# Transposes, a projection and a gate product laid on 64-row tiles of TensorE, with new orders and banks

## What was changed

Transposes of 128 rows become two of 64 rows each (`flip_halves`), on the two row halves of the array, which write to two banks. Keys and queries of one sequence become one product of 64 rows by 128 columns of weights, so that the two sequences use the two row halves. The gate's products alternate between the halves. The products of `inverses` and `window_spread` are split into two of 64 columns, and `window_weights` transposes 63 rows in place of 128. The normalised rows and their transposes get padded layouts for this. ScalarE copies keys and queries out of PSUM in four pieces, where VectorE did it in one. The order of all engines, the lags and the banks are set anew.

```diff
-        key_w = sb("key_w", [128, 128])
-        qry_w = sb("qry_w", [128, 128])
+        kq_w = sb("kq_w", [128, 2, C])
...
+            def flip_halves(out, of):
+
+                for t in range(2):
+                    rows = slice(64 * t, 64 * t + 64)
+                    last = nc.tensor.transpose(out[:, t, :], of[rows, :], ident[rows, rows])
+                return last
...
             def gate(p):
                 free("gate", p)
                 until_drained(pe, "n2st", p)
-                for q in range(4):
-                    last = mm(bank_of("gate")[0:HALF, EXPERTS * q:EXPERTS * q + EXPERTS], n2st[0:C, p % 2, ln_cols(q)],
-                              g_w[:, :], start=True, stop=True)
+                for b in range(2):
+                    for half in range(2):
+                        rows = slice(64 * half, 64 * half + 64)
+                        last = mm(banks_of("gate")[0:HALF, half, EXPERTS * b:EXPERTS * b + EXPERTS],
+                                  n2st[rows, p % 2, b, half, 0:HALF], g_w[rows, :], start=True, stop=True)
...
                 for qt in range(4):
-                    last = flip(bank_of("et")[0:96, QUARTER * qt:QUARTER * qt + 128],
-                                sn[:, qt, :, :].rearrange("p n m -> p (n m)"))
+                    last = nc.tensor.transpose(bank_of("et")[0:96, QUARTER * qt:QUARTER * (qt + 1)],
+                                               sn[0:QUARTER, qt, :, :].rearrange("p n m -> p (n m)"),
+                                               ident[0:QUARTER, 0:QUARTER])
...
-                        last = mm(bank_of("rp")[:, (2 * b + lt) * 128:(2 * b + lt + 1) * 128], spread[:, b, lt, :],
-                                  hi_half(wt[:, w0:w0 + 128]), start=True, stop=True)
+                        for c in (slice(0, 64), slice(64, 128)):
+                            last = mm(bank_of("rp")[c, (2 * b + lt) * 128:(2 * b + lt + 1) * 128],
+                                      spread[:, b, lt, c], hi_half(wt[:, w0:w0 + 128]), start=True, stop=True)
...
                 for half in range(2):
-                    last = flip(bank_of("hn")[0:HALF, 128 * half:128 * half + 128],
-                                ht[:, p % 3, half * HALF:(half + 1) * HALF])
+                    last = flip_halves(banks_of("hn")[0:HALF, :, C * half:C * half + C],
+                                       ht[:, p % 3, half * HALF:(half + 1) * HALF])
...
-                mm(bank_of("kq")[:, 0:LENGTH], key_w[:, :], xt[:, p % 2, 0:LENGTH], start=True, stop=True)
-                mm(bank_of("kq")[:, LENGTH:2 * LENGTH], qry_w[:, :], xt[:, p % 2, WIN // 2:WIN // 2 + LENGTH],
-                   start=True, stop=True).then_inc(filled["kq"], 1)
+                for b in range(2):
+                    rows = slice(64 * b, 64 * b + 64)
+                    last = mm(banks_of("kq")[:, b, 0:LENGTH], kq_w[rows, :, :].rearrange("p k u -> p (k u)"),
+                              xt[rows, p % 2, :], start=True, stop=True)
+                last.then_inc(filled["kq"], 1)
...
                 for hp in range(HP):
-                    last = mm(banks_of(f"rb{b}")[:, hp // 2, TOKENS * (hp % 2):TOKENS * (hp % 2) + TOKENS],
-                              pick[:, HP * b + hp, :], hi_half(rden[:, :]), start=True, stop=True)
+                    for c in (slice(0, 64), slice(64, 128)):
+                        last = mm(banks_of(f"rb{b}")[c, hp // 2, TOKENS * (hp % 2):TOKENS * (hp % 2) + TOKENS],
+                                  pick[:, HP * b + hp, c], hi_half(rden[:, :]), start=True, stop=True)
...
                 for half in range(2):
-                    last = flip(bank_of("h2n")[0:HALF, 128 * half:128 * half + 128],
-                                h2t[:, half * HALF:(half + 1) * HALF])
+                    last = flip_halves(banks_of("h2n")[0:HALF, :, C * half:C * half + C],
+                                       h2t[:, half * HALF:(half + 1) * HALF])
...
-                for q in range(4):
-                    last = flip(bank_of("n2st")[:, ln_cols(q)], n2[:, q, :])
+                for b in range(2):
+                    for half in range(2):
+                        at = 64 * (2 * b + half)
+                        last = flip_halves(banks_of("n2st")[:, :, at:at + 64], n2[:, 2 * half + b, :])
...
                     for ep in range(EP):
-                        last = flip(banks_of(f"yn{half}")[0:HALF, b, 128 * ep:128 * ep + 128],
-                                    yt[:, ep, ln_cols(2 * half + b)])
+                        at = C * (EP * b + ep)
+                        last = flip_halves(banks_of(f"yn{half}")[0:HALF, :, at:at + C],
+                                           yt[:, ep, ln_cols(2 * half + b)])
...
+            def keys_queries(p):
+                hold(act, t_summed, p)
+                until_filled(act, "kq", p)
+                for k, first in ((0, 0), (1, WIN // 2)):
+                    for b in range(2):
+                        last = nc.scalar.activation(kq[64 * b:64 * b + 64, k, 0:LENGTH - first],
+                                                    banks_of("kq")[64 * k:64 * k + 64, b, first:LENGTH], ACT.Copy)
+                last.then_inc(drained["kq"], 1)
```

More of the change, by code:

```diff
@@ L46, with use @@
 TURNS = PAIRS + 6
+MAP_BANKS = [b for b in range(8) if b - BANK["kq"] not in (0, 1)][:5]
+PRODUCT_BANKS = [b for b in range(8) if b - BANK["kq"] not in (0, 1) and b - BANK["hn"] not in (0, 1)]
 def bank_users():
     last, before = {}, {}
+    def use(step, p, banks):
+        before[step, p] = list(dict.fromkeys(last[b] for b in banks if b in last))
+        for b in banks:
+            last[b] = (step, p)
     for turn in range(TURNS):
@@ L55, in bank_users @@
             if 0 <= p < PAIRS:
[L56 to L60, removed]
+                use(step, p, range(bank, bank + banks))
+                if p == 0 and step == "kq":
+                    use("maps", 0, MAP_BANKS)
+                if p == 0 and step == "hn":
+                    use("products", 0, PRODUCT_BANKS[:4])
     return before
@@ L173, in banks_of, with token_rows @@
             return psum[:, BANK[step]:BANK[step] + 2, :]
+        def token_rows(step):
+            return banks_of(step)[0:HALF, :, 0:2 * C].rearrange("p b (half c) -> p half b c", half=2)
         def cst(name, rows=128):
@@ L219, in audio_tower @@
         block = ctx.enter_context(nc.Block())
-        EARLY_LOADS, LATE_LOADS, FIRST_LOADS = 10, 8, 5
-        spare = [b for b in range(8) if b not in (BANK["kq"], BANK["hn"])]
+        EARLY_LOADS, LATE_LOADS, FIRST_LOADS = 10, 9, 5
         def stage(turn, lag, step, *what):
@@ L231, in _ @@
             sp.dma_start(const[:, :], io["const"][:, 0:CONST_KEPT]).then_inc(first_loaded, 16)
+            for k, name in enumerate(("W_key", "W_qry")):
+                for b in range(2):
+                    sp.dma_start(kq_w[64 * b:64 * b + 64, k, :], io[name]).then_inc(first_loaded, 16)
             sp.wait_ge(zeroed, 1)
[L233 to L236, removed]
             def set_up():
@@ L271, in _ @@
             for turn in range(TURNS):
+                stage(turn, 1, load_rows)
+                if turn == 1:
+                    set_up()
+                stage(turn, 4, denominators)
                 stage(turn, 0, load_columns)
[L273 to L277, removed]
+                stage(turn, 3, maxima)
                 stage(turn, 6, store)
@@ L293, in expert_sum @@
                 until_drained(pool, f"yn{half}", p)
-                q = yw[:, half]
-                for width in (4, 2, 1):
+                link(nc.gpsimd.tensor_tensor(yw[:, half, 0], yw[:, half, 0], yw[:, half, 1], ALU.add))
+                q = yw[:, half, 0]
+                for width in (2, 1):
                     link(nc.gpsimd.tensor_tensor(q[:, :, 0:width, :], q[:, :, 0:width, :],
@@ L357, in h2_rows @@
                 until_filled(act, "h2n", p)
-                nc.scalar.activation(h2[:, p % 3, :, :].rearrange("p q c -> p (q c)"),
-                                     bank_of("h2n")[0:HALF, 0:4 * C], ACT.Copy).then_inc(drained["h2n"], 1)
+                nc.scalar.activation(h2[:, p % 3, :, :].rearrange("p (half b) c -> p half b c", half=2),
+                                     token_rows("h2n"), ACT.Copy).then_inc(drained["h2n"], 1)
             def norm1_cols(p):
@@ L363, in norm1_cols @@
                 until_filled(act, "nst", p)
-                nc.scalar.activation(nst[:, p % 2, :], bank_of("nst")[:, 0:PAIR], ACT.Copy
+                nc.scalar.activation(nst[:, p % 2].rearrange("p b half (t r) -> p (b half) t r", t=2),
+                                     banks_of("nst")[:, :, 0:256].rearrange("p t (q r) -> p q t r", r=64), ACT.Copy
                                      ).then_inc(drained["nst"], 1)
@@ L369, in norm2_cols @@
                 until_filled(act, "n2st", p)
-                nc.scalar.activation(n2st[:, p % 2, :], bank_of("n2st")[:, 0:PAIR], ACT.Copy
```

(165 more changed lines are left out.)

197 lines of the change are left out of this document (55 added, 142 removed), and 18 rows, old and new, of the table PE_STEPS.

## The computation

```python
# x: (64, 256, 64); WIN = 9, so 248 tokens are left of each sequence
key = einsum('nwsc,cu->nwsu', x_win, W_key)
qry = einsum('nwc,cu->nwu', x_ctr, W_qry)
score = einsum('nwsu,u->nws', tanh(qry[:, :, None, :] + key + b), v)
h = einsum('nwsc,nws->nwc', x_win, softmax(score, axis=2))
n = layernorm(h)
q, k, val = (n @ WQ), (n @ WK), (n @ WV)              # 8 heads of 64
A = softmax(einsum('bshc,bthc->bsth', q, k) * SCALE, axis=2)
h = h + einsum('bsth,bthc->bshc', A, val).reshape(B, S, H * C) @ Wout + bout
n2 = layernorm(h)
topk_scores, topk_idx = top_k(n2 @ Wg.T + bg, 2)       # combine: softmax of the two, else 0
for e in range(8):
    y = relu(n2 @ W1[e].T + b1[e]) @ W2[e].T + b2[e]
    out = out + combine[..., e:e + 1] * y
return h + out
```

## Where the time went without the edit

| what | value |
|---|---|
| time, median of 3 (lowest to highest) | 1440.7 us (1440.38 to 1441.63) |
| the profiled execution's own time | 1440.41 us |
| its span in the trace | 1438.5 us |
| busy TensorE matmuls / weight loads | 1386.6 us (96%) / 686.1 us (48%) |
| busy VectorE / ScalarE / GpSimd | 1076.3 us (75%) / 821.2 us (57%) / 424.1 us (29%) |
| chain that ended last, by engine | PE 93%, DVE 3%, ACT 2% |
| mean granted TensorE clock | 0.997 of 2.4 GHz |

### One profiled run, no edit

The page is one execution under the profiler, slowest core; times in us unless marked ns, Lnnn a source line. Parts: engine busy times, 40 slices in busy tenths (PEclk is TensorE's granted clock), DMA queues, the critical chain, the costliest instruction groups (busy, mean ns, idle before and its releaser), DMA issues.

```text
span 1438.5 us, 26381 instructions
## 1 busy us (share of the span) xinstructions
PE 1386.6 (96%) x10410; PEld 686.1 (48%) x10410; DVE 1076.3 (75%) x2453; ACT 821.2 (57%) x1061; POOL 424.1 (29%) x804
## 2 busy tenths in 40 slices
PE   5789999999999999999999999999999999999996
PEld 3434544455544445554454555444455544444432
DVE  2568777778877777887777788777778877777644
ACT  1145566555656655565665565665556666655653
POOL 2232123333222333322233332233333223331113
PEclk9999999999999999999999999999999999999998
DMA  3000000000000000000000000000000000000000
GB/s 84 8 10 9 9 2 13 13 13 13 13 13 1 13 13 13 13 13 12 2 13 13 13 13 14 7 7 13 13 13 13 13 6 8 13 9 6 6 8 8
DMA packets 41090, 17.51 MB, mean 12 GB/s; under 512 B 35204, under 2 KB 40452, under 8 KB 40902
## 3 DMA queue, kind: packets, MB, share of 16 engines
q1 hardware_dynamic: 40102, 14.74, 4.1%
q10 hardware_dynamic: 864, 1.07, 0.3%
HBM read 10.72 MB, written 4.06 MB: 10 GB/s over the span
## 4 chain that ended last, share of the span: by engine, by line
PE 93%; DVE 3%; ACT 2%; DMA 0%; issue 0%; POOL 0%; SPq 0%; POOLq 0%; DVEq 0%; ACTq 0%
PE psum L791 16%; PE psum L835 15%; PE psum L780 15%; PE psum L846 15%; PE psum L762 9%; PE psum L813 4%; PE psum L868 4%; PE psum L801 4%; PE psum L879 3%; PE psum L944 2%; PE psum L822 2%; PE psum L927 1%; PE psum L858 1%; PE psum L928 1%; DVE mx L559 1%; PE psum L905 1%
## 5 line engine op out<-in xcount | busy, mean ns | idle before, releaser
L296 POOL TENSOR_TENSOR yw<-yw 124x512 f32<-124x512 f32 (+2 forms) x192 | 160.6, 837 | 899.8 <-DVE yw L550 889.8
L559 DVE TENSOR_REDUCE mx<-psum 128x4 f32<-128x992 f32 x256 | 294.8, 1183 | 49.0 <-PE psum L813 48.8
L341 ACT ACTIVATE prob<-psum 124x992 f32<-124x992 f32 x256 | 248.2, 996 | 122.4 <-PE psum L791 122.3
L791 PE MATMUL psum<-g,nst 64*124 64x496 f32 x1024 | 256.1, 599 | 1.3 <-ACT prob L341 1.0
L329 ACT ACTIVATE hid<-psum 128x992 f32<-128x992 f32 x256 | 251.6, 1000 | 8.7 <-PE psum L780 6.8
L780 PE MATMUL psum<-n2st,w 64*128 64x496 f32 x1024 | 241.0, 581 | 1.5 <-DVE utn L541 0.8
L835 PE MATMUL psum<-hid,w 128*64 128x496 f32 x1024 | 232.5, 585 | 0.3 <-ACT hid L329 0.3
L846 PE MATMUL psum<-prob,nn 124*64 124x496 f32 x1024 | 232.4, 585 | 0.0
L335 ACT ACTIVATE yt<-psum,b 128x496 f32<-128x496 f32 x128 | 84.4, 694 | 185.5 <-PE psum L835 185.5
L347 ACT ACTIVATE ut<-psum 128x496 f32<-128x496 f32 x128 | 74.9, 585 | 182.3 <-PE psum L846 182.3
L310 POOL TENSOR_TENSOR tanh<-kq 128x28 f32<-128x28 f32 (+8 forms) x288 | 142.6, 495 | 105.7 <-DVE kq L686 105.7
(11 more groups left out here) (115 smaller groups left out, 1662.5 us busy)
## 6 DMA issues: line engine op xcount, KB each, us to landing
xt<-in_xT SPq DMA_DIRECT2D x32, 128.0 KB, 3.4
xin<-in_x SPq DMA_DIRECT2D x32, 128.0 KB, 2.2
out<-res SPq DMA_DIRECT2D x32, 124.0 KB
const<-in_const SPq DMA_DIRECT2D x1, 524.0 KB, 4.3
hid<-in_W1T ACTq DMA_DIRECT2D x1, 512.0 KB, 6.5
w<-in_W2T SPq DMA_DIRECT2D x1, 512.0 KB
g<-mneg SPq DMA_DIRECT2D x32, 15.5 KB
den<-ut SPq DMA_DIRECT2D x32, 15.5 KB
```

What stands on the lines that cost most here:

```text
L296: link(nc.gpsimd.tensor_tensor(q[:, :, 0:width, :], q[:, :, 0:width, :], q[:, :, width:2 * width, :], ALU.add))
L341: nc.scalar.activation(prob[0:HALF, i % 4, :].rearrange("p (k n) -> p k n", k=2), banks_of(f"s{i}")[0:HALF, :, 0:PAIR], ACT.Exp).then_inc( ...
L559: V.tensor_reduce(mx[:, st, :, 2 * four:2 * four + 2, b], banks_of(f"mx{i}")[:, :, 0:PAIR].rearrange("p r (k s) -> p r k s", k=2), AX.X, A ...
L791: last = mm(banks_of(f"s{i}")[0:HALF, par, 0:PAIR], nst[rows, p % 2, keys], g[rows, p % 2, 2 * four:2 * four + 2, b * TOKENS:(b + 1) * TOK ...
```

## Timing with the edit

| | before | after |
|---|---|---|
| median (lowest to highest) | 1440.8 us (1440.4 to 1441.6) | 1413.0 us (1412.4 to 1419.3) |
| span of the profiled execution | 1438.5 us | 1410.5 us |

What follows compares the result with a forecast made beforehand. The prediction took TensorE to bound the kernel, busy 44.99 of 45 us; terms of -22, -15, -40, -10 and about +2 us sum to -85 us, giving 1356 us, range 1312 to 1410.

Steps and rivals of the forecast that it cites:

- The transposes were forecast at -40 us: Halved transposes on TensorE: about 900, each expected to save 44 ns, -40 us.
- a middle between two bounds: Halved transposes: a pair expected between 66 and 110 ns, saving 22 to 66 ns; 44 taken.
- waits at +2 us: New waits that the new order brings to TensorE, put at about +2 us.
- Keys and queries, -22 us forecast: Keys and queries matmuls, 43.7 us: two row halves side by side should halve this, -22 us.
- The gate, -15 us forecast: Gate matmuls, 29.8 us, wait for weight loads into one half; alternating halves should save about 15 us.
- The small splits, -10 us forecast: The smaller splits of TensorE work, put at -10 us by estimate.
- The strongest way to the other side: Halved transposes' two float32 loads go one after the other: +90 us, near 1485 us; chance of slower 0.15.

## Review

### Why the prediction had the direction right and the size wrong

**The main cause.** Halving the transposes made the kernel faster. With nothing but the transposes of yt, ht, h2t and the normalised rows whole again, the new kernel took 1453.3 us instead of 1413.0; with nothing but the yt transposes halved, the old kernel took 1427.9 instead of 1440.7. In the new order the rest of the change is no gain without the halves: 1453.3 is 13 us above the old kernel. That order was made for the halves, and no run has the rest of the change in the old order. The transposes were forecast at -40 us; undoing them cost 40 us. That these agree so closely is in part luck: the forecast took 44 ns a pair as a middle between two bounds, while starts show 49 ns, from which changes of tiling and waits take a part (below).

**Why halves are faster.** In a run of transposes the old kernel starts one every 109 ns, the new one a pair of halves every 60 ns. The forecast left open whether the loads, with as many columns as before, would bind at 110 ns. They don't: the two loads of a pair start 4 to 10 ns apart in an undisturbed run and last 137 ns each, on two halves of the array, and the next pair's follow after 60 ns. By the Trainium skill, "TensorEngine Tiling (Array Packing)", section Tiling Modes, different tiles can load weights and multiply in parallel; the trace agrees, with the 60 ns for a pair.

**The step that failed: waits at +2 us.** The forecast allowed 2 us for new waits: it argued from VectorE's 35.97 busy us of 45 that TensorE would stay the only bound. VectorE's load hardly changed, but TensorE now reaches, twice a turn, banks from which VectorE hasn't yet taken the maxima of the scores. With these reductions cut to half of the keys (1.18 to 0.67 us each) the kernel took 1389.5 us instead of 1413.0: 23 us were lost there, 0.56 us in each steady turn and some 8 us while the pipeline fills. Without this loss the time, 1389.5 us, lies inside the range given, though still 33 us above the forecast; the terms below are the rest. With whole transposes, a turn 1.27 us longer, TensorE stood idle nowhere in the steady turns: the wait is the part of the gain that VectorE's pace gives back.

**Keys and queries, -22 us forecast, -14 measured from starts.** The forecast halved busy time. But busy time holds the tail of each short run, which the next step overlaps: it is 43.7 us where starts make 31 us. From starts the step took 0.97 us a turn before and 0.54 after, so it was nearly halved, but from a smaller base. The four matmuls of a turn started 216 to 320 ns apart before; after, they start two at a time, 6 ns apart, and the pairs 314 ns apart.

**The gate, -15 us forecast, about -11 us.** Its products streamed 8 columns and started every 108 ns on one row half, as did their weight loads, which last 185 ns each; so the loads bind them, as forecast. But the other half was not idle: the next step's products ran there between them. Gate and the score products behind it together went from 2.86 to 2.52 us a turn. No run isolated the gate.

**The small splits, -10 us forecast, +12 measured from starts.** The bfloat16 products run as a pair of halves at the pace of one whole one; with them whole again the kernel took 1415.6 us, not to be told from 1413.0. The transposes of sn gain only where the wait behind them is gone (0.20 us a turn for 0.44 before); with the wait they take 0.57, which is 4 of the 12 us. Another 5 are the transposes of mx and sc, of which those of mx have 64 columns now and had 16 before.

**A term that the sum did not have: changes of tiling.** A change from 64-column to whole-array work cost 0.10 us, in two places of the run with whole bfloat16 products. The old kernel shows the same price: behind the last 496-column product of a step the next step starts after 0.41 us where the tiling stays (14 places a turn) and after 0.51 where it changes (5 places). The Trainium skill, "TensorEngine Tiling (Array Packing)", section Tiling Modes, says that changing the mode drains TensorE; the trace agrees, and 0.1 us is the size. The yt transposes alone bring three more such changes a turn into the old order: 0.39 us of the 0.78 a turn that the pace promised were left. In the new order the halves of n, nn and ht stand between 64-row products and cost no change: the four transposes of n take 0.24 us a turn, and 0.59 when whole, where the pace makes 0.20 of these 0.35. Those of yt stand next to work tiled otherwise in either form.

**A second such term: the large products, +19 us.** The sum had nothing for the products with 496 streamed columns and the output projection, whose work is untouched. They took 0.59 us more a turn (31.60 instead of 31.01), and still 0.57 with the waits on the maxima gone. This came with the new order and not with the halves: with the transposes whole again in the new order these products took 0.66 us a turn more than in the old kernel, and with the yt transposes halved in the old order no more than there. In the timeline of the kernel after, four of them take 0.83 us between others of the same tiling (731.43 to 732.26), and 1.03 behind the short transposes of ht (719.46 to 720.49) and ahead of 64-column work (720.49 to 721.52):

```profile
719.46 1.10 PE L824 MATMUL psum<-g,nst 64*124 64x496 f32 x4
720.49 1.10 PE L814 MATMUL psum<-n2st,w 64*128 64x496 f32 x4
721.52 1.89 PE L906 MATMUL psum<-utn,o_w 128*64 128x248 f32 x16
...
731.43 1.00 PE L824 MATMUL psum<-g,nst 64*124 64x496 f32 x4
732.26 1.83 PE L835 MATMUL psum<-nst,a_w 64*128 64x496 f32 x8
```

Which part of the 19 us is changes of tiling, no run parts.

**What held.** The strongest way to the other side, loads one after the other and 1485 us, fell with the 60 ns pairs. ScalarE had room for the copies: in the steady stretch it is busy 28.56 of 44 us.

### What to carry to other kernels

Size a short step by the time from its first start to the next step's first start, not by busy time: it then includes the drain and leaves out the tail, and steps that run beside one another on different parts of the array have to be taken together. When the bounding engine gets faster, look for the banks that it takes back soonest after another engine's long instruction: in this kernel waits on an engine at about 80% busy gave back 23 us of the gain. A new order is not free either: here it cost 19 us in products that nobody had touched. In this kernel a part that is tiled otherwise than its neighbours paid about 0.1 us at each change, so halves are worth most next to work with the same tiling.

### What was not expected of the hardware

TensorE's weight loads and matmuls on one row half didn't wait for the end of a step on the other half: with the gate on rows 0 to 63 in the old kernel, a score product of the next step started 0.47 us after the gate's first (714.49 and 714.96), ahead of the gate's last ones (715.06 and 715.16), which come earlier in the program. And idle time in a trace can understate a wait: 0.40 us of idle time a turn stood for 0.56 us.
